# Probabilities times values in one batch per attention step, with two sets of probability buffers

### Which function is being tuned?

```python
score = jnp.einsum('bhqd,bhkd->bhqk', qh, kh) / math.sqrt(HEAD_DIM)   # 8 x 32 x 256 x 256
attn = jax.nn.softmax(score, axis=-1)
out = jnp.einsum('bhqk,bhkd->bhqd', attn, vh)
x = x + jnp.tanh(g_xattn[0]) * (out @ Wfc.T + bfc)
...
shared = _mlp(ln(x), sh_gate, sh_up, sh_down)      # 512 -> 2048 -> 512
routed = _mlp(ln(x), r_gate, r_up, r_down) * comb_w[:, None]
x = x + jnp.tanh(g_ffn[0]) * (shared + routed)
```

### What was edited?

The four units of a step's probabilities times values are issued in one row, behind unit 1 of the next step. Before, units 0 and 1 stood behind unit 5 of the step itself and units 2 and 3 behind unit 1 of the next. `probs` gets a second set of four buffers, 16 KB more on each partition, used by the steps in turn, and ScalarE waits for the product of two steps back in place of one. The wait for the transposed values moves with the product. The scratch space for dynamic DMAs is set to 1024.

```diff
-        probs = sb("probs", [P, 4, RH, S], f32, att)
+        probs = sb("probs", [P, 2, 4, RH, S], f32, att)
...
-                        if u % 2 == 0 and not (first and s == 0):
-                            act.wait_ge(pv_ok, 4 * (n - 1) + p + 1)
-                        nc.scalar.activation(probs[:, p, 2 * (u % 2):2 * (u % 2) + 2, :],
+                        if u % 2 == 0 and not (first and s < 2):
+                            act.wait_ge(pv_ok, 4 * (n - 2) + p + 1)
+                        nc.scalar.activation(probs[:, s % 2, p, 2 * (u % 2):2 * (u % 2) + 2, :],
...
-            def pv_unit(n, p, bb, c):
+            def pv_unit(n, s, p, bb, c):
...
-                              probs[:, p, r, :], start=kt == 0, stop=kt == 1)
+                              probs[:, s % 2, p, r, :], start=kt == 0, stop=kt == 1)
...
                         if u == 1 and not (first and s == 0):
-                            for p in (2, 3):
-                                pv_unit(n - 1, p, (s - 1) % STEPS // CHUNKS, (s - 1) % CHUNKS)
-                        if u == 5:
-                            if c == 0:
+                            if c == 1:
                                 pe.wait_ge(vt_cp, 2 * t + bb + 1)
-                            for p in (0, 1):
-                                pv_unit(n, p, bb, c)
+                            for p in range(4):
+                                pv_unit(n - 1, (s - 1) % STEPS, p, (s - 1) % STEPS // CHUNKS, (s - 1) % CHUNKS)
...
-            for p in (2, 3):
-                pv_unit(N - 1, p, 1, CHUNKS - 1)
+            for p in range(4):
+                pv_unit(N - 1, STEPS - 1, p, 1, CHUNKS - 1)
...
-    nc = bacc.Bacc("TRN2", target_bir_lowering=False, num_devices=1)
+    nc = bacc.Bacc("TRN2", target_bir_lowering=False, num_devices=1, dynamic_dma_scratch_size=1024)
```

More of the change, by code:

```diff
@@ L105, in a_split @@
             return aT_h if high else aT_l
-        pflat = probs[:, :, :, :].rearrange("p a r s -> p (a r s)")
+        pflat = probs[:, 0, :, :, :].rearrange("p a r s -> p (a r s)")
         wq_raw, wkv_raw = pflat[:, 0:DC * D], pflat[:, DC * D:DC * D + 2 * DC * KV]
```

### What does the profiler show before the change?

How to read it: one execution, slowest core, us unless ns; L and a number is a source line. 1 busy time by engine, 2 the same in 40 slices (tenths; PEclk the granted TensorE clock), 3 DMA queues, 4 the chain that set the end, 5 groups by cost and what they waited for, 6 DMA issues and landing times.

```text
span 1004.7 us, 14045 instructions
## 1 busy us (share of the span) xinstructions
PE 962.4 (96%) x5108; PEld 748.4 (74%) x5108; DVE 517.9 (52%) x876; ACT 317.9 (32%) x587; POOL 139.6 (14%) x65
## 2 busy tenths in 40 slices
PE   4699999999999798999999999999999999999998
PEld 3566666766676465888888888888888888778887
DVE  7567888778678895452423333332424242333333
ACT  5065566557455367431111111111111111112110
POOL 4201201301200310400301103003030030110000
PEclk9759999999799899999999999999999999999999
DMA  7852344434245521100100101001001000000012
GB/s 257 173 131 75 90 105 91 94 75 100 64 89 115 150 34 64 64 1 1 63 1 1 63 1 56 6 0 63 0 0 63 0 0 0 1 1 1 1 58 110
DMA packets 33276, 56.71 MB, mean 56 GB/s; under 512 B 4304, under 2 KB 20176, under 8 KB 31824
## 3 DMA queue, kind: packets, MB, share of 16 engines
q1 hardware_dynamic: 33232, 56.13, 21.6%
HBM read 41.17 MB, written 14.68 MB: 56 GB/s over the span
## 4 chain that ended last, share of the span: by engine, by line
PE 76%; issue 16%; DVE 4%; POOL 2%; DMA 1%; ACT 1%; SPq 0%; POOLq 0%; DVEq 0%; ACTq 0%
PE bank L983 22%; PE bank L984 21%; PE bank L985 21%; PE bank L1038 3%; PE bank L1058 3%; PE bank L1048 2%; DVE mcol L695 2%; PE bank L988 1%; POOL xa L392 1%; POOL cx_l L361 1%; PE bank L1274 1%; DMA q_st<-q_scr 1%; DMA xa<-x 1%; DVE stats L729 0%; DVE oN L810 0%
## 5 line engine op out<-in xcount | busy, mean ns | idle before, releaser
L950 DVE TENSOR_TENSOR hid<-bank,silu 128x512 f32<-128x512 f32 x72 | 49.8, 691 | 353.0 <-ACT silu L652 353.0
L983 PE MATMUL bank<-x2T_l,w_h 128*128 128x512 f32 x576 | 225.0, 391 | 0.0
L984 PE MATMUL bank<-x2T_h,w_l 128*128 128x512 f32 x576 | 224.4, 390 | 0.0
L985 PE MATMUL bank<-x2T_h,w_h 128*128 128x512 f32 x576 | 224.4, 390 | 0.0
L695 DVE TENSOR_REDUCE mcol<-bank 128x2 f32<-128x512 f32 x256 | 169.9, 677 | 55.7 <-PE bank L1038 55.3
L652 ACT ACTIVATE silu<-bank 128x512 f32<-128x512 f32 x72 | 43.1, 599 | 482.4 <-PE bank L985 482.4
L579 ACT ACTIVATE probs<-bank 128x512 f32<-128x512 f32 x256 | 150.0, 595 | 138.9 <-PE bank L1048 138.5
L1038 PEld LDWEIGHTS bank<-k_st,q_st 65*128 65x128 f32 x512 | 96.6, 208 | 51.2 <-DVE mcol L695 18.8
L1038 PE MATMUL bank<-k_st,q_st 65*128 65x256 f32 x512 | 117.6, 320 | 16.8 <-DVE mcol L695 9.8
L983 PEld LDWEIGHTS bank<-x2T_l,w_h 128*128 128x128 f32 x576 | 108.4, 188 | 23.3 <-issue 0.8
L985 PEld LDWEIGHTS bank<-x2T_h,w_h 128*128 128x128 f32 x576 | 108.3, 188 | 22.7
(11 more groups left out here) (108 smaller groups left out, 940.3 us busy)
## 6 DMA issues: line engine op xcount, KB each, us to landing
w_raw<-w_ffn SPq DMA_DIRECT2D x9, 1536.0 KB, 6.5
q_st<-q_scr SPq DMA_DIRECT2D x96, 128.0 KB, 3.9
xa<-x SPq DMA_DIRECT2D x4, 1024.0 KB, 7.4
cx_raw<-ctxT SPq DMA_DIRECT2D x16, 256.0 KB, 3.5
q_scr<-qx_h SPq DMA_DIRECT2D x16, 256.0 KB, 2.1
q_scr<-qx_l SPq DMA_DIRECT2D x16, 256.0 KB, 2.3
out<-xa SPq DMA_DIRECT2D x16, 256.0 KB, 2.0
k_st<-k_scr SPq DMA_DIRECT2D x24, 128.0 KB, 3.8
```

The source lines that it names most:

```text
L950: v.tensor_tensor(hid[:, ic, :], bank[2 * ic + 1][:, :], silu[:, ic, :], ALU.mult).then_inc(hid_ok, 1)
L983: mm(out, a_h, b_l, start=start, stop=False)
L984: mm(out, a_l, b_h, start=False, stop=False)
L985: return mm(out, a_h, b_h, start=False, stop=stop)
```

### How fast was the old version?

| what | value |
|---|---|
| median of 3 runs | 1008.22 us |
| lowest, highest | 1004.84, 1008.63 us |
| the profiled execution, its own time | 1006.44 us |
| the profiled execution, its span | 1004.7 us |
| mean granted clock of TensorE, share of full speed | 0.969 |
| PE busy in the span | 962.4 us, 96% |
| DVE busy in the span | 517.9 us, 52% |
| ACT busy in the span | 317.9 us, 32% |
| first and last start of a matmul of probabilities and values | 61.6 and 394.2 us |
| matmul records of that kind | 1024, two for each of 512 matmuls |

### What happened to the run time?

Slower: a run takes 1.1% more time than it did.

| | before | after |
|---|---|---|
| median, us | 1004.93 (6 runs) | 1016.96 (6 runs) |
| lowest to highest, us | 1001.34 to 1008.63 | 1013.14 to 1023.61 |
| profiled execution, span, us | 1004.7 | 1014.7 |
| its mean granted clock of TensorE | 0.969 | 0.961 |

The change made the kernel slower by 1.1%: the ratio of the times is 1.0109, with a 95% interval of 1.0081 to 1.0136. The three later runs of the kernel before are why its median differs from the one ahead of the prediction. Some executions of a kernel run over 1.5% longer than its fastest, at a lower granted clock (three of thirteen later ones of the kernel before, 1012.51, 1037.2 and 1039.05 us); ratios are worked out without them.

The account below looks back on a forecast made before the run. TensorE was taken to bound most of the attention part. Savings of 3 to 3.5 us in each of the first three blocks and 1 us in the last, less 0.5 us at the end, made about 10 us: 998 us, range 990 to 1006.

Parts of the forecast that it names:

- a sum of 10 us saved: Attention part: 3 to 3.5 us for each of the first three blocks, 1 us for the last, 0.5 us lost at its end.
- The 0.50 us per joined batch: Product batches in attention: joined batch 1.68 us in place of 2.18, so 0.50 us saved per step, 16 us over 32 steps.
- the passage: TensorE going into and out of matmuls on 32-column weights; one of two such passages per step falls away, saving 0.50 us.
- The step that failed: Second halves without projection: TensorE will wait for the maxima there instead; still 3 to 3.5 us gained per early block, 1 last.
- its strongest case for the other side: Attention: 1.7 us burst starves VectorE, backlog paid in units without filler, gaps lower the clock; about 1012 us, slower given 0.05.
- The 0.5 us feared at the end of attention: End of attention: four units instead of two stand ahead of the last chain, 0.5 us lost.

### Why was the prediction wrong?

The forecast was 998 us, 990 to 1006, from a sum of 10 us saved. The kernel took 1016.96 us against 1004.93, 12 us more. In the traces the span grew by 10.0 us. A step is called heavy below if its second half, units 4 to 7, holds projections, and light if it holds none; a light half has only score matmuls, a few transposes and the product.

**The main cause of the outcome.** In the kernel before, two of the four units stood in the second half of each step. Where that half holds no projection (steps 1, 6 and 7 of a block, and nearly all of the last block), VectorE sets the pace there, and those matmuls filled time in which TensorE would have waited for the maxima. The change moved them into the first half of the next step, where VectorE runs out of scores while TensorE is at the product. Such a step takes 9.63 us before and 10.50 us after, with VectorE busy for 8.69 us in both: all 0.87 us is added idle time of VectorE. From its unit 4 to the batch behind unit 1 of the next step 5.36 us passed with two units of the product in between and 5.38 us with none, with VectorE busy for all but 0.03 us of it; the batch that follows grew by 0.86 us, and nothing was saved for it. With the four units joined only for the heavy steps and the very first step, and the old places kept for the rest, the kernel took 994.43 us, 0.9893 times the one before (0.9849 to 0.9936). With them joined only in the light places it took 1029.83 us, 1.0237 times (1.0136 to 1.0339).

**The 0.50 us per joined batch.** The prediction took it that a longer batch goes on at the pace of its weight loads, 0.59 us for two units more. The two units more measured 0.86 us (1.86 against 1.00), because the 0.41 us behind the loads, which were read as a cost of leaving the batch, were mostly matmuls that had fallen behind their loads: the 16 extra records went through at 54 ns each, not at 37. So the passage is worth 0.23 us by the batch alone, 7 us over 32 steps in place of 16. In heavy steps the gain was 0.27 to 0.42 us in nearly every case, 4.9 us over the 14 lengths that could be compared at full clock.

**The step that failed: what a light half costs.** The prediction said that TensorE will wait for the maxima there "instead", saw the right places (three steps of a block and nearly all of the last), and counted this as a gain not made: 3 to 3.5 us gained in each of three blocks and 1 us in the last. It is a loss. At full clock steps 6 and 7 lost 0.74 to 0.87 us each and four steps of the last block 0.55 to 0.86 us. With the falls of the clock, the first three blocks together with the first step of the last lost 4.9 us, where about 10 us of gain had been expected, and the seven lengths from step 1 of the last block on lost 5.3 us. What was missed is the balance of a unit without filler. Two such units in a row, from the kernel before:

```profile
313.30 0.39 PE L1048 MATMUL bank<-q_st,k_st 66*128 66x512 f32 x1
...
313.77 0.39 PE L1048 MATMUL bank<-q_st,k_st 66*128 66x512 f32 x1
```

Undisturbed, a unit takes TensorE only 0.47 us (the distance of these two transposed score matmuls, with a pair of score matmuls between them), against 0.68 us of VectorE for the reduction that it feeds. A half of four such units is 1.9 us of TensorE against 2.7 us of VectorE, before VectorE's other work. So the 1.09 us of product in it had been nearly free, and moved out of it, it had to be paid elsewhere.

**The clock.** The prediction named it in its strongest case for the other side: the 1.7 us burst starves VectorE, its backlog is paid in units without filler, and the gaps bring the clock down, about 1012 us. This comes nearest to what happened, with VectorE starved at the joined batch and the clock lower, and it was given 1 chance in 20; its time was still about 5 us too short, and the length of the burst is not what does it (below). TensorE was at 1.2 GHz for (1 - 0.969) x 2 x 1004.7 = 62 us before and (1 - 0.961) x 2 x 1014.7 = 79 us after. What that costs is seen in two executions of the same step 7 in the kernel after, which differ by 1.62 us (12.12 and 10.50), with 3.4 us at half clock in the longer one. At that rate the 17 us more are about 8 us of time, an estimate from these two rows, so most of the 10.0 us in the trace; the waits themselves, less what the heavy steps gained, are the remaining 2 us.

All runs give the same picture, with a larger share for the waits. Worked out in the same way from each run's span and clock, the time at 1.2 GHz was 59 us on average in ten runs of the kernel before (34 to 73), 77 us in the six of the kernel after (65 to 92), 46 us in ten with the product joined only for the heavy steps (34 to 62), and 89 us in four with it joined only in the light ones (72 to 97). By the same 0.48 us for each us at half clock, an estimate, the clock makes 8 of the 12 us that the change cost and leaves 4 us to the waits. It makes 6 of the 11 us that were gained by joining in heavy places alone, and the 4.5 us that are left are what 15 batches at 0.3 us give.

In the kernel after, all four lengths with a fall where the kernel before had none belong to light places (steps 7, 1 and 6 of the first three blocks and one of the last block), with 3.3 to 3.5 us at half clock each. The six lengths of steps 6 and 7 in the first three blocks tell the same in all six traces. A stretch of over 3 us at half clock stands in none of them in the kernel before, none with the order of before and two sets of buffers (one shorter stretch, 1.9 us), and none with the product joined only for the heavy steps; in two in the kernel after, in five with the product in two bursts in the first half, and in all six with it joined only in the light places. The long step 7, just before the clock fell and just after, and then the same stretch before the batch in the step 7 that kept its clock (length, then busy time of TensorE's matmuls, its loads, VectorE, ScalarE and GpSimd, then the granted clock):

```profile
138.40:142.40 4.00, 2.80 (x14) 1.54 (x12) 4.00 (x8) 3.25 (x8) 0.00 (x0) 1.00 0.34 132
142.50:145.90 3.40, 3.40 (x31) 1.58 (x34) 1.03 (x2) 2.33 (x4) 0.00 (x0) 0.51 0.59 105
...
317.90:321.90 4.00, 2.79 (x14) 1.54 (x13) 4.00 (x8) 3.34 (x8) 0.00 (x0) 1.00 0.31 120
```

TensorE was busy for 2.80 of 4.00 us ahead of the fall, in the units without filler, and the joined batch then went through at 1.2 GHz. In the other step it was busy for 2.79 of 4.00 us and the clock stayed, so not every such stretch brings a fall. That TensorE's added idle time brings the falls rests on this company of place and amount; the clock itself was not held fixed in any run, and how often it falls varies from run to run (mean granted clocks of 0.955 to 0.968 in six runs of the kernel after, the lowest with the longest time of 1023.61 us).

The Trainium skill, in "TensorE: Matmul & The Clock Gate", section "A second HAM failure mode: psum-queue depth-cycling", describes a kernel whose TensorE idles briefly and often between groups of matmuls, so that the clock swings between its two levels. The traces here agree: in the longer step 7 TensorE's loads waited 0.31, 0.77, 0.78 and 0.52 us ahead of four pairs of score matmuls in a row, and 3.4 us at the lower level followed. The same page, in "Terms", puts the penalty of throttled time at the share of pulses held back, a half of it here; the pair of steps gives 1.62 / 3.4 = 0.48.

**What held.** No time was lost or gained by the buffers: with the two sets of buffers alone and the units in their old places, the eight steps that were compared had their old lengths within 0.01 us. The 0.5 us feared at the end of attention did not show: the last transpose into `oB` starts 9.94 us later than before, and the span is 10.0 us longer. A burst cut in two, with a unit in between but still in the first half, did not help (1021.21 to 1028.25 us in three runs, 1.020 times before, 1.0054 to 1.0346): most of VectorE's idle time moved from the transpose to the reductions, 82.2 us in all against 79.9 with the joined batch and 68.2 before.

### What carries over to other kernels?

Work that stands where an engine would wait anyway is nearly free, and moving it to where that engine, or the one it feeds, is short of time costs its full length. So before work is gathered into one batch to save a passage, price both places, half by half of the loop, with the other engine's busy time beside it: here 0.3 us saved per heavy step stood against 0.55 to 0.87 us lost per light one. Gather where filler remains and leave it spread where none does; that alone turned 1.0109 into 0.9893.

### What did the runs show of the hardware?

A batch of float32 matmuls on 32-column weights, four bands at a time, takes 1.00 us for 16 records and 1.86 us for 32, at full clock and from its start to the start of the next ordinary matmul. Its weight loads come at 37 ns in the short batch and at 45 ns in the long one (1.45 us for 32), so the loads' pace in a short batch does not tell the matmuls' pace. An entry and an exit together cost only about 0.23 us, as worked out from these rows.

The clock fell to 1.2 GHz behind a stretch in which no wait of TensorE's loads was longer than 0.78 us (busy for 2.80 of 4.00 us), and it stayed at full level behind a twin of that stretch (2.79 of 4.00 us). A slightly idler loop on TensorE cost more by the clock than by its waits: an estimated 8 of 12 us over all runs, if the idle time is what brings the falls.
